# GroupNorm and attention: the statistics of the next image in 12 finishing rows in place of 24

## What was changed

`FINISH` goes from 24 to 12. With it `STATS_FROM` and `LAG` go from 8 to 20: measuring begins in step 20 of an image and ends with step 51, and 12 steps are unrolled behind it. The 23 operations are put into steps 0 to 7 of these 12, up to four in a step, and TensorE's three parts into steps 0, 2 and 6. The loop up to `STATS_FROM` now exists for the first image as well.

```diff
--- before.py
+++ after.py
@@ -31,7 +31,7 @@
     NORM_COUNT = ROWS * TOK * GC
     HALF_COUNT = ROWS * J * GC // 2
     assert C == P and J == 2 and ROWS * J * GC == 512 and BLOCKS % UNROLL == 0
-    FINISH = 24
+    FINISH = 12
     STATS_FROM = ROWS - FINISH - GROUPS
     assert STATS_FROM % UNROLL == 0 and FINISH % UNROLL == 0
     X_AHEAD = 2
@@ -137,11 +137,10 @@
         STAT_STEPS = 23
         MEANS_READY, SQUARES_READY, RSTD_READY = 1, 7, 21
         STAT_AT = J * HEADS * (HC + 1)
-        STAT_MM_AT = (0, 6, 20)
-        STAT_OPS_AT = {0: ((1,),), 1: ((2,),), 2: ((3,),), 3: ((4,),), 4: ((5,),), 5: ((6,), (7,)), 7: ((8, 9),),
-                       8: ((10,),), 9: ((11,),), 10: ((12,),), 11: ((13,),), 12: ((14,),), 13: ((15,),),
-                       14: ((16,),), 15: ((17,),), 16: ((18,),), 17: ((19,),), 18: ((20,),), 19: ((21,),),
-                       21: ((22,), (23,))}
+        STAT_MM_AT = (0, 2, 6)
+        STAT_OPS_AT = {0: ((1,),), 1: ((2,), (3,), (4,), (5,)), 2: ((6,), (7,)), 3: ((8, 9), (10,), (11,), (12,)),
+                       4: ((13,), (14,), (15,), (16,)), 5: ((17,), (18,), (19,), (20,)), 6: ((21,),),
+                       7: ((22,), (23,))}
 
         block = ctx.enter_context(nc.Block())
 
@@ -198,11 +197,10 @@
                     for i in range(SETTLE):
                         step(g + i // UNROLL * UNROLL, 0, i % UNROLL, par, i, None,
                              None if last else (img + 1, 1 - par, ROWS - LAG + i))
-                if start < STATS_FROM:
-                    with eng.Fori(0, (STATS_FROM - start) // UNROLL) as t:
-                        for u in range(UNROLL):
-                            step(t * UNROLL + g + start, t * UNROLL + start, u, par, None, None,
-                                 None if last else (img + 1, 1 - par, t * UNROLL + (ROWS - LAG + start + u), first))
+                with eng.Fori(0, (STATS_FROM - start) // UNROLL) as t:
+                    for u in range(UNROLL):
+                        step(t * UNROLL + g + start, t * UNROLL + start, u, par, None, None,
+                             None if last else (img + 1, 1 - par, t * UNROLL + (ROWS - LAG + start + u), first))
                 with eng.Fori(0, GROUPS // UNROLL) as t:
                     for u in range(UNROLL):
                         step(t * UNROLL + g + STATS_FROM, t * UNROLL + STATS_FROM, u, par, None,
```

## The program it belongs to

```python
# x: (16, 64, 256, 128) f32; W_qkv: (384, 128); b_qkv: (384,)
def _L0_conv_ref(x, W_qkv, b_qkv):
    ...
    scale = C ** 0.5
    qkv = jnp.einsum('bglc,dc->bgld', x, W_qkv) + b_qkv
    ...
    score = jnp.einsum('bghlc,bghmc->bghlm', q, k) / scale
    score = jax.nn.softmax(score, axis=-1)
    out = jnp.einsum('bghlm,bghmc->bghlc', score, v)
    ...
def _gn(v, G=32, eps=1e-5):
    ...
    m = jnp.mean(g, axis=(1, 2, 4), keepdims=True)
    s = jnp.var(g, axis=(1, 2, 4), keepdims=True)
    return ((g - m) / jnp.sqrt(s + eps)).reshape(v.shape)
...
x = x + _L0_conv_ref(_gn(x), L0_conv_W_qkv, L0_conv_b_qkv)
```

## The kernel as it stood

| | |
|---|---|
| median of 3 executions | 3928.96 us (3916.19 to 3929.4) |
| the profiled execution | 3916.19 us, span 3914.4 us |
| PE busy | 3812.6 us, 97% |
| DVE busy | 3771.5 us, 96% |
| ACT busy | 3055.1 us, 78% |
| POOL busy | 2477.5 us, 63% |
| chain that ended last | PE 90%, SPq 3%, DMA 2%, DVE 2%, issue 2% |
| mean granted clock | 0.994 |
| DMA queue q1 | 92.0% of 16 engines |

### Its profile

How to read it: one execution, slowest core, us unless ns; L and a number is a source line. 1 busy time by engine, 2 the same in 40 slices (tenths; PEclk the granted TensorE clock), 3 DMA queues, 4 the chain that set the end, 5 groups by cost and what they waited for, 6 DMA issues and landing times.

```text
span 3914.4 us, 145758 instructions
## 1 busy us (share of the span) xinstructions
PE 3812.6 (97%) x44133; PEld 2970.9 (76%) x44133; DVE 3771.5 (96%) x7138; ACT 3055.1 (78%) x8193; POOL 2477.5 (63%) x3089
## 2 busy tenths in 40 slices
PE   3999999999999999999999999999999999999998
PEld 2777777777777777777777777777777777777777
DVE  6999999999999999999999999999999999999999
ACT  2778887777877778778887788877787887787887
POOL 1566675666756667566675656756666676566585
PEclk9999999999999999999999999999999999999999
DMA  8999999999999999999999999999999999999989
GB/s 205 211 215 214 211 215 211 215 198 211 215 210 207 208 212 214 211 201 209 213 214 211 203 213 217 212 211 203 211 213 212 213 212 212 216 191 179 180 182 177
DMA packets 2442054, 811.34 MB, mean 207 GB/s; under 512 B 2179072, under 2 KB 2441600, under 8 KB 2441600
## 3 DMA queue, kind: packets, MB, share of 16 engines
q1 hardware_dynamic: 2311040, 679.97, 92.0%
q10 hardware_dynamic: 130560, 125.86, 11.7%
HBM read 134.42 MB, written 134.22 MB: 69 GB/s over the span
## 4 chain that ended last, share of the span: by engine, by line
PE 90%; SPq 3%; DMA 2%; DVE 2%; issue 2%; ACT 1%; POOL 0%; ACTq 0%; DVEq 0%; POOLq 0%
PE s_bank L302 26%; PE qk_bank L280 26%; PE o_bank L318 18%; PE v_bank L290 11%; PE xt_bank L272 6%; PE v_bank L287 3%; DMA pt_lo<-p_lo 2%; SPq L233 1%; SPq L237 1%; DVE first_bn L468 1%; DVE p_lo L439 1%; DVE neg_max L432 0%; ACT prob L397 0%; DMA pt_hi<-p_hi 0%; SPq L244 0%
## 5 line engine op out<-in xcount | busy, mean ns | idle before, releaser
L603 POOL TENSOR_SCALAR p_hi<-prob 128x1024 f16<-128x1024 f32 x1024 | 1109.1, 1083 | 1384.5 <-ACT prob L397 1132.8
L397 ACT ACTIVATE prob<-s_bank,neg_max 128x256 f32<-128x256 f32 x4096 | 1613.5, 487 | 178.4 <-POOL y_ring L619 81.7
L439 DVE SCALAR_TENSOR_TENSOR p_lo<-prob,p_hi 128x1024 f16<-128x1024 f32 x1024 | 1359.6, 1328 | 46.4 <-POOL p_hi L603 15.2
L378 ACT ACTIVATE qk<-qk_bank,b_in 128x256 f32<-128x256 f32 x2048 | 860.6, 471 | 608.8 <-PE qk_bank L280 607.4
L432 DVE TENSOR_REDUCE neg_max<-s_bank 128x2 f32<-128x512 f32 x2048 | 1305.4, 677 | 23.2 <-PE s_bank L302 22.8
L302 PE MATMUL s_bank<-qk 64*128 64x256 f32 x8192 | 1165.3, 403 | 20.5 <-issue 19.1
L280 PE MATMUL qk_bank<-xc,w_norm 128*128 128x256 f32 x4096 | 1163.9, 407 | 0.0
L619 POOL TENSOR_TENSOR y_ring<-image,o_norm 128x256 f32<-128x256 f32 x1024 | 1052.2, 1028 | 3.8 <-DMA out_dram<-y_ring 2.8
L280 PEld LDWEIGHTS qk_bank<-xc,w_norm 128*128 128x128 f32 x4096 | 696.9, 190 | 394.1 <-issue 334.2
L302 PEld LDWEIGHTS s_bank<-qk 64*128 64x128 f32 x8192 | 707.0, 186 | 239.5 <-issue 190.7
L318 PE MATMUL o_bank<-v_hi,pt_lo 128*128 128x65 f16 x8192 | 852.3, 193 | 30.7 <-issue 15.1
(11 more groups left out here) (72 smaller groups left out, 2089.7 us busy)
## 6 DMA issues: line engine op xcount, KB each, us to landing
out_dram<-y_ring SPq DMA_DIRECT2D x512, 256.0 KB, 3.0
image<-in_x_dram ACTq DMA_DIRECT2D x480, 256.0 KB, 3.5
pt_hi<-p_hi SPq DMA_TRANSPOSE x1024, 3.8
pt_lo<-p_lo SPq DMA_TRANSPOSE x1024, 3.3
image<-in_x_dram SPq DMA_DIRECT2D x4, 2048.0 KB, 16.2
w_in<-in_L_conv_W_qkv_dram SPq DMA_DIRECT2D x1, 192.0 KB, 2.4
b_in<-in_L_conv_b_qkv_dram SPq DMA_DIRECT2D x3, 0.5 KB, 2.1
```

The source lines that it names most:

```text
L378: ins = act.activation(qk[:, v % 2, t, :], qk_bank[:, t * TOK:(t + 1) * TOK], ACT.Identity, bias=b_in[:, t:t + 1])
L397: ins = act.activation(prob[:, m, c:c + TOK], s_bank[m][h][:, a * TOK:(a + 1) * TOK], ACT.Exp, bias=neg_max[:, m, h, a:a + 1])
L439: dve.scalar_tensor_tensor(out=p_lo[:, v % 2, :], in0=prob[:, v % 2, :], scalar=P_SCALE, in1=p_hi[:, v % 2, :], op0=ALU.mult, op1=ALU.subt ...
L603: pool.tensor_scalar(p_hi[:, v % 2, :], prob[:, v % 2, :], P_SCALE, 1.0, ALU.mult, ALU.mult).then_inc(phi_done, 1)
```

## Expected

Steady rows were taken as bound by TensorE at 3.66 us, measuring rows and the eight packed rows by VectorE. 3929 us + 18 for the packed rows - 3 for the first image gave 3944 us, range 3910 to 3975.

## Timing with the edit

Run time went up by 1.3%.

The changed kernel takes 3974.32 us (median; 3972.85 to 3979.83), the kernel before 3929.18 us (3916.19 to 3932.91): ratio 1.0126, 95% interval 1.0113 to 1.0137, so 45 us slower. The profiled execution of the kernel before was its fastest (3916.19 us), so the two traces lie 56.8 us apart (3971.2 against 3914.4), some 12 us more than the medians.

What follows compares the result with a forecast made beforehand.

Steps and rivals of the forecast that it cites:

- What an operation costs: VectorE's statistics in the packed rows: an estimated 13 short operations at about 0.1 us and 10 long at about 0.55, 6.8 us.
- The eight rows: Packed rows behind measuring: VectorE needs 8 x 3.3 + 6.8 = 33.2 us against TensorE's 29.3, an excess of 3.9 us.
- The failing step: Finishing rows: an excess of 3.9 us in place of 2.7, so +1.2 us for each of 15 images, +18 us.
- rows moved into loops: Rows taken out of the unrolled part: they run in loops at a steady pace with no jump cost.
- A term of the other sign: First image: fewer rows of the next are brought in during its first eight rows, credited with 3 us less.
- The rival of the prediction: Finishing stage: excess belongs to long unrolled part and 22 disturbed rows, shrinks 1.7 us per image, about 3903 us; faster 0.22.
- No room for a lead: Packed rows right behind the measuring rows: VectorE has no lead there; no separate size given.

## Review

### Why the prediction had the direction and missed the size

**The main cause.** The change is 45 us slower above all because the 23 small operations of VectorE stand in eight rows. With this packing alone, and the finishing part left at 24 rows, the kernel took 3977.19 us against 3931.7, 45.5 us more. In those eight rows VectorE has no idle time and becomes the bound: they take 33.0 us where TensorE needs 8 x 3.66 = 29.3. In the kernel before, most rows hold one such operation. A row has 0.49 us to spare (3.66 less 3.17); 14 of the 23 are short and add 0.1 us, 9 are long and add some 0.55, a little too much. Over steps 40 to 62 the excess, the time beyond 3.66 us a row, is 0.62 us per image, and 3.87 with the packing.

**What an operation costs.** The prediction counted 10 long operations at 0.55 us and 13 short ones at 0.1, 6.8 us in all. The trace shows these very counts, but a long one adds 0.64 us, and the sum is 7.7. Long ones start beside an operation of GpSimd, and most of them end just behind its end. With six operations left out, the time fell by 21 us. With all operations of a row put right behind each other the kernel took 4016.07 us: long ones stayed, and each had to wait for the end of the one before it.

**The eight rows came out as summed, partly by luck.** 33.2 us was predicted, 32.9 us is the mean of twelve images. Two errors cancel: the row without operations takes 3.17 us and not 3.3 (1.0 us less in eight rows), and the operations cost 0.9 us more. That VectorE would pass TensorE's pace there, and in which rows, was right.

**The failing step: the excess that was set against the old one.** The prediction took VectorE's excess in the eight packed rows, 3.9 us, in place of TensorE's excess in all 24 finishing rows, 2.7 us, and so got +1.2 us per image, 18 us in all. The two are not the same measure. On the same 24 rows of TensorE the packed kernel has an excess of 5.3 us in the mean of twelve images, not 3.9, since rows outside the eight keep an excess of their own. And the 2.7 us came from one image, which has the largest excess of the twelve; their mean is 2.1 us. So the term is +3.2 us per image, of which the unlike measures hid 1.4 and the single image 0.6. VectorE's records over steps 40 to 62 give the same +3.2 (3.87 less 0.62). That is 49 us by the traces and 45.5 by the times; the profiled execution of the kernel before was its fastest, 13 us below the median, so the traces may show a little too much.

**A term that was not in the sum: where the code lies.** The prediction said that rows moved into loops show no cost; their pace agrees (3.67 us in the free loop rows of the changed kernel, in the mean of steps 4 to 19). But in the changed program TensorE stopped a second time behind each of the five jumps to the next pair of images, for 1.4 to 1.65 us, and ran at 1.2 GHz for up to 10.2 us. With 32 instructions put ahead of TensorE's program and nothing else changed, the second stop was gone and the kernel took 3956.76 us, 17.6 us less. The Trainium skill, "Runtime: NRT & Kernel Launch", section "🔬 Instruction fetch mechanics", says that instructions are streamed in blocks and that a taken branch out of the present ones stalls. By that rule, the first stall at each jump agrees (3.3 to 4.3 us, before and after). That the second one comes from where a block ends is not shown.

**A term of the other sign, not settled.** Packed rows alone cost 45.5 us; packed rows in the shorter finishing part, with the second stall removed, cost 25 us. So some 20 us come back. In the traces 10 us of it lie in the first two images (483.6 against 493.9 us from the first `p_lo` to the 127th) and 2.3 us at the jumps. Near the start, from 65 to 105 us, TensorE's stops of over 1 us last 6.4 us in sum in the one and 14.6 in the other. The 32 instructions by themselves shortened these stops from 12.2 to 6.4 us, so the position of the code is a rival here to the shorter finishing part; no run separates them. The prediction credited 3 us in the first image, for fewer rows loaded early, which no run tested. What makes the rest wasn't tried.

**The rival of the prediction fell.** It held that the excess belonged to the long unrolled part and to 22 disturbed rows, and would shrink by 1.7 us per image, to 3903 us. With the long part kept and only the packing changed, the excess did not stay but grew by 3.2 us per image, and with half of that part gone the kernel was still 45 us slower.

**No room for a lead.** That VectorE comes out of the measuring rows without a lead was named as a reason. Eight free rows ahead of the packed ones gave 9.4 us back, of 45.5: a true but small part.

### What to carry to other kernels

Where two engines run within some tenths of a microsecond per row of each other, count the spare time of the second one per row, and give each row no more than that: the same operations that are nearly hidden one by one become the critical path when they are collected. Put a small operation on VectorE where GpSimd is idle, since beside it 0.15 us can become the rest of GpSimd's operation; but don't chain dependent ones right behind each other, since each then waits for the end of the last. When an old excess is replaced by a new one, take both from the same rows of the same engine, and from many images. After a change of code length look at the stalls behind each jump before the loss is put down to the schedule.

### What the runs showed of the hardware

- Operations of 0.15 to 0.2 us on VectorE took 0.5 to 1.05 us beside GpSimd, and ended 0.03 to 0.11 us behind the end of GpSimd's operation in the four cases that were read off one by one. Some that start 0.05 to 0.11 us behind the start of `p_hi` stay short, four in each image of the changed kernel. Operations that read PSUM were not stretched: `v_lo` and `o_norm` kept their 0.41 and 0.47 us, and the `st<-o_bank` ones 0.15.
- Dependent small operations right behind each other on VectorE start 0.03 to 0.04 us after the end of the one before; independent neighbours overlap by some 0.08 us in the records.
- 32 instructions more ahead of TensorE's program left the work as it was and made the kernel 17.6 us faster: the place of a jump's target costs up to 3.2 us at each of five jumps (122.0 less 106.0, by five), the stall of 1.5 us and the longer half clock behind it.
- Loops of four rows cost nothing to be seen against unrolled rows. In the last image, where no statistics are made, both kernels take 3.64 to 3.66 us a row, in the loops and in the unrolled part.
